# Attention rows: eight pairs of tiles scaled by ScalarE, five by VectorE with one scalar per partition

## The chip, the cores and the metric

The kernel runs on one core of one Trainium2 chip. Its metric is the device time of that core in microseconds (us). Five engines work beside each other: TensorE (PE in the profile; PEld is its weight load), VectorE (DVE), ScalarE (ACT), GpSimd (POOL) and SyncE (SP), each with a queue of its own that it works off in order.

## What is computed

A graph of 3125 nodes and 103125 edges (sorted by destination) goes through four layers: two sums over neighbours, a layer with eight relations, and an attention layer. Only the last one is touched by the change:

```python
alpha = (x_i * att_src).sum(-1) + (x_j * att_dst).sum(-1) + (ef * att_edge).sum(-1)
alpha = jax.nn.leaky_relu(alpha, NEG_SLOPE)
amax = jax.ops.segment_max(alpha, dst, num_segments=N)
e = jnp.exp(alpha - amax[dst])
denom = jax.ops.segment_sum(e, dst, num_segments=N)
alpha = e / (denom[dst] + 1e-16)
msg = x_j * alpha[..., None]
out = jax.ops.segment_sum(msg, dst, num_segments=N)
```

There are H = 4 heads of C = 32 columns each, so every edge has a row `x_j` of 128 numbers and four weights `e`.

## The kernel before

The edges are cut into 806 tiles of 128 edges (one per partition), and the tiles into 31 chunks of K = 26 tiles, which are worked on as 13 pairs, numbered 0 to 12. The attention stage is a pipeline over chunks, and its parts stand in one program per engine, tied together by semaphores alone; the order on each engine is written out by hand.

- **GpSimd** (`gather_rows`, L579 to L593) gathers the rows of the edges' sources from `tab3` in HBM: one indirect DMA per tile (L586), 128 rows of 132 numbers each (128 features and 4 scores) into `xg3[s]`, one of two buffers. It goes two chunks ahead of the weighting: the gathers of chunk i+2 overwrite the rows of chunk i, and wait in six parts (`RELEASE`, of 4, 4, 4, 4, 4 and 6 tiles) until the pairs of chunk i that lie there are weighted (semaphore `s_xw`). Before a chunk it waits for its indices, which ScalarE copies (`s_ixr`).
- **VectorE** (`chunk`, L1355) does for chunk i: `rescale`, then for each pair `tile_pair` (L1326): two one-hot tiles of 128x256 (L1243), then one multiplication (L1334) that weights both tiles of the pair, 128x256 numbers, with the exponents `e_two` broadcast over the 32 columns of a head. Between the pairs stand the steps of the scores of chunk n = i+1: `add_scores` (L1265, waits until all rows of chunk n have landed) behind pair 5, then running maxima, links between tiles, exponents (up to L1318, behind pair 9), and at the end `first_pairs` (L1338): pairs 0, 1 and 2 of chunk n already, once PE has turned a factor (L1341). Two one-hot steps for target scores (`half_onehots`, L1225) stand in front of pairs 3 and 4.
- **ScalarE** (`weights`, L754) copies for each chunk a row of links (L756), waits for the chunk's gathers, copies the next indices (L724), copies 26 small tables (L751) whose places it loads into registers, and takes the exponent (L764).
- **PE** (`chunk`, L1712) adds up each tile with two products (L1721 and L1722), or four where a tile reaches into the next block; before each pair it waits for the pair's rows on `s_xw`. Before pair 4 stands `turn_scores` (L1685), which waits for `add_scores` of the next chunk.

The operands of the weighting are in SBUF and in fp32: `xg3[s]` (rows of 132), `e_two` (one number per tile and head) and `xw3`, the weighted rows.

## Time and profile before

| what | value |
|---|---|
| median of 3 runs | 2979.33 us (2975.68 to 2980.93) |
| the profiled execution | 2980.62 us |
| its span | 2978.8 us |
| busy share of the span | PE 72%, PEld 61%, DVE 54%, ACT 18%, POOL 55% |
| PE clock granted | 0.659 mean, 0.50 in the whole attention stage (1.2 GHz) |
| attention stage | about 1779 to 2936 us from the span's start |

The page has busy times of each engine over the span, the span in 40 slices of 74.5 us (each digit is a busy share in tenths), and the costliest groups of instructions. The share over the whole span is an average over stages; POOL works only in slices 10 to 39. The windows and the timeline of the trace give single stretches. In a timeline a row is one instruction or a run of equal ones, with start, duration, and in brackets how long the engine sat idle before it and what released it. "issue" means that the profile shows nothing that it waited for.

### The profile page before, as it was taken

How to read it: one execution, taken by the hardware profiler on the slowest of the kernel's cores; microseconds unless marked ns; L12 is line 12 of the kernel's file. 1: busy time of each engine (PE TensorE's matmuls, PEld its weight loads, DVE VectorE, ACT ScalarE, POOL GpSimd, SP SyncE). 2: the span in 40 equal slices, each digit the busy share in tenths (PEclk: the TensorE clock that was granted, in tenths of full speed). 3: DMA queues.
4: the chain of work that ended last, by engine and by line, in shares of the span. 5: the costliest groups of instructions: out<-in, count | busy, mean ns of one | idle time of the engine just before them, and what ended most of it. 6: DMA issues, size and time to landing. Idle time of an engine off the chain costs nothing.

```text
span 2978.8 us, 51816 instructions
## 1 busy us (share of the span) xinstructions
PE 2133.5 (72%) x13727; PEld 1824.7 (61%) x13728; DVE 1620.0 (54%) x4446; ACT 534.8 (18%) x1565; POOL 1643.3 (55%) x1623
## 2 busy tenths in 40 slices
PE   2999798976667666666766653777777777777774
PEld 1444487964556655556656643777777777677774
DVE  7999765655434434333433453555555555555556
ACT  3777833321000000000000011111111111111102
POOL 0000000003777777777777737777777777777760
PEclk7999799988676667676666665555555555555555
DMA  3000000016222222222222223222222222222210
GB/s 60 0 0 0 0 1 1 0 43 180 57 58 60 59 59 58 61 58 58 60 59 58 55 75 77 72 71 73 72 74 77 75 72 72 72 71 72 60 43 22
DMA packets 184795, 163.51 MB, mean 55 GB/s; under 512 B 136958, under 2 KB 151019, under 8 KB 184747
## 3 DMA queue, kind: packets, MB, share of 16 engines
q0 software_dynamic: 51584, 107.40, 15.1%
q1 hardware_dynamic: 133163, 55.53, 7.5%
q8 instruction: 24, 0.39, 0.1%
q14 instruction: 24, 0.20, 0.0%
HBM read 146.00 MB, written 16.82 MB: 55 GB/s over the span
## 4 chain that ended last, share of the span: by engine, by line
POOL 40%; PE 23%; issue 18%; DVE 7%; DMA 4%; PEld 3%; ACT 3%; SPq 0%; DVEq 0%; POOLq 0%; ACTq 0%; PEldq 0%
POOL arena L568 22%; POOL arena L586 17%; PE ps L1627 7%; PE ps L1721 6%; PEld ps L1563 3%; PE ps L1563 3%; DMA arena<-tab,idx_two 3%; PE ps L1722 2%; PE ps L1519 1%; PE ps L1602 1%; ACT arena L669 1%; DVE arena L1243 1%; DVE arena L791 1%; DVE arena L1334 1%; ACT arena L641 1%
## 5 line engine op out<-in xcount | busy, mean ns | idle before, releaser
L568 POOL DMA_INDIRECT arena<-tab,idx_two x806 | 775.7, 962 | 955.5 <-issue 949.4
L586 POOL DMA_INDIRECT arena<-tab,idx_two x806 | 865.8, 1074 | 291.0 <-issue 283.4
L1519 PE MATMUL ps<-arena 128*128 128x128 f32 x3224 | 682.3, 385 | 345.0 <-DMA arena<-tab,idx_two 243.6
L1519 PEld LDWEIGHTS ps<-arena 128*128 128x128 f32 x3224 | 603.5, 283 | 424.1 <-issue 424.1
L1721 PE MATMUL ps<-arena 128*128 128x128 f32 x1660 | 639.5, 489 | 96.0 <-DVE ps L1353 48.0
L942 DVE TENSOR_SCALAR arena<-wide,rel 128x256 f32<-128x256 f32 x806 | 252.6, 387 | 559.4 <-PE ps L1519 559.3
L1721 PEld LDWEIGHTS ps<-arena 128*128 128x128 f32 x1660 | 445.2, 328 | 112.3 <-issue 109.5
L1722 PEld LDWEIGHTS ps<-arena 128*128 128x128 f32 x1660 | 453.5, 333 | 0.0
L1722 PE MATMUL ps<-arena 128*128 128x4 f32 x1660 | 354.7, 284 | 0.0
L1627 PE MATMUL ps<-arena 128*128 128x350 bf16 x806 | 265.7, 479 | 20.3 <-ACTq L654 15.4
L1243 DVE TENSOR_SCALAR arena<-wide,rel 128x256 f32<-128x256 f32 x806 | 253.3, 351 | 2.8
L1563 PEld LDWEIGHTS ps<-arena 128*128 128x128 bf16 x3750 | 210.8, 98 | 6.7 <-issue 6.5
L1563 PE MATMUL ps<-arena 128*128 x3750 | 211.4, 220 | 4.9 <-DVEq L1033 4.9
L669 ACT ACTIVATE arena<-ps 128x350 f32 x403 | 197.5, 490 | 77.0 <-PE ps L1630 41.0
L956 DVE TENSOR_TENSOR arena<-Hn 128x1400 bf16<-128x1400 f16 (+1 forms) x217 | 181.0, 834 | 20.3 <-PE ps L1630 5.8
L712 ACT ACTIVATE idx_two<-hidx 128x26 int32 (+1 forms) x31 | 6.8, 224 | 957.1 <-PE ps L1519 957.1
L1334 DVE TENSOR_TENSOR arena<-arena 128x256 f32<-128x256 f32 x403 | 170.0, 422 | 0.0
L1685 PE MATMUL ps<-ident,arena 128*104 128x128 f32 x31 | 14.1, 454 | 204.8 <-DVE arena L1230 181.5
L1265 DVE TENSOR_TENSOR arena<-arena 128x104 f32<-128x104 f32 x31 | 10.6, 342 | 259.4 <-DMA arena<-tab,idx_two 259.4
L724 ACT ACTIVATE idx_two<-idx 128x26 int32 (+1 forms) x31 | 6.9, 224 | 766.3 <-DMA arena<-tab,idx_two 700.4
L1685 PEld LDWEIGHTS ps<-ident,arena 128*104 128x104 f32 x31 | 5.0, 163 | 207.5 <-DVE arena L1230 177.9
L1627 PEld LDWEIGHTS ps<-arena 128*128 128x128 bf16 x806 | 65.4, 118 | 101.6 <-ACT arena L669 45.2
(233 smaller groups left out, 1859.3 us busy)
## 6 DMA issues: line engine op xcount, KB each, us to landing
arena<-tab,idx_two POOLq DMA_INDIRECT x1612, 2.5
arena<-dst_lo_row SPq DMA_DIRECT2D x31, 832.0 KB
tab<-arena SPq DMA_DIRECT2D x25, 512.0 KB, 2.6
arena<-in_edge_attr_dram SPq DMA_DIRECT2D x30, 208.0 KB
arena<-in_dst_dram SPq DMA_DIRECT2D x4, 338.0 KB
...
```

What stands on the lines that cost most here:

```text
L568: pool.indirect_dma_start(out=xg[:, k, :], out_offset=None, in_=tab2, in_offset=bass.IndirectOffsetOnAxis(ap=idx_two[:, s, k:k + 1], axis= ...
L586: pool.indirect_dma_start(out=xg3[s][:, k, :], out_offset=None, in_=tab3, in_offset=bass.IndirectOffsetOnAxis(ap=idx_two[:, s, k:k + 1], a ...
L669: act.activation(count[:, :, bass.ds(base, W)], ps[:, (p % 8) * BK:(p % 8) * BK + HI * W].rearrange("p (w b) -> p b w", b=HI), ACT.Copy).t ...
L942: dve.tensor_scalar(oh[:, k, :], wide[:, :], rel[:, bass.ds(i * K + k, 1)], None, ALU.is_equal).then_inc(r.oh, 1)
L956: dve.tensor_tensor(pair_oh[q], wide_pair[:, :, 0:n], code16[:, bass.ds(i * K + 4 * q, n)].unsqueeze(1).broadcast_to([P, HI * W, n]), ALU. ...
L1243: dve.tensor_scalar(oh3[:, k, :], wide[:, :], rel[:, bass.ds(i * K + k, 1)], None, ALU.is_equal).then_inc(main.oh, 1)
L1334: dve.tensor_tensor(xw3[:, two, :].rearrange("p k (h c) -> p k h c", c=C), xg3[s][:, two, 0:D].rearrange("p k (h c) -> p k h c", c=C), e[: ...
L1519: return pe.matmul(acc[:, bass.ds(b * P + w * P, P)], one, xg[:, k, :], start=False, stop=False, skip_group_check=True)
L1563: last = pe.matmul(acc[:, o:o + P], slabs[h][:, c:c + P], parts[:, m, bass.ds(row, P)], start=False, stop=False, skip_group_check=True)
L1627: pe.matmul(ps[:, bank:bank + HI * W], src_oh[k // 4][:, :, k % 4], pair_oh[k // 4][:, :, k % 4], start=(k % 2 == 0), stop=False)
L1721: pe.matmul(acc[:, bass.ds(b * P + w * P, P)], one, xw3[:, k, :], start=False, stop=False, skip_group_check=True)
L1722: return pe.matmul(ps[:, bass.ds(b * H + (LIVE * P + w * H), H)], one, e[:, k, :], start=False, stop=False, skip_group_check=True)
```

## The change

Pairs 3 to 10 are weighted by ScalarE: a new `weigh` issues eight activations per pair (two tiles times four heads), each a copy of 128x32 numbers with the exponent of that tile and head as its scale, one number per partition. Pairs 0, 1, 2, 11 and 12 stay on VectorE, but in place of one 128x256 multiplication there are eight `tensor_scalar` operations of 128x32. ScalarE's program is put in another order: `copy_targets` is cut into halves that stand between the pairs it weighs, and it weighs pairs of chunk n-1 while it prepares chunk n. A second semaphore `s_xa` counts the pairs weighted by ScalarE; PE and GpSimd wait for it too, and PE waits on the one-hots' own count for those pairs. The one-hots stay on VectorE for all pairs.

```diff
+BY_SCALAR = (3, 4, 5, 6, 7, 8, 9, 10)
+BY_VECTOR = tuple(p for p in range(PAIRS) if p not in BY_SCALAR)
...
                 for part in RELEASE:
-                    pool.wait_ge(s_xw, PAIRS * i + part[1] // 2)
+                    pairs = part[1] // 2
+                    pool.wait_ge(s_xw, len(BY_VECTOR) * i + sum(p < pairs for p in BY_VECTOR))
+                    pool.wait_ge(s_xa, len(BY_SCALAR) * i + sum(p < pairs for p in BY_SCALAR))
...
+            def weigh(i, s, j, p):
+
+                act.wait_ge(s_exp, i + 1)
+                act.wait_ge(s_xg[s], 16 * K * (j + 1))
+                act.wait_ge(main.mm, mm(1) + K * i + 2 * p + 2)
+                for k in (2 * p, 2 * p + 1):
+                    for h in range(H):
+                        c = slice(h * C, (h + 1) * C)
+                        last = act.activation(xw3[:, k, c], xg3[s][:, k, c], ACT.Copy, scale=e_two[:, s, h * K + k:h * K + k + 1])
+                last.then_inc(s_xa, 1)
+
+            def weights(n, s, j, more=True, weighing=None):
...
+                    if weighing is not None:
+                        weigh(*weighing, 3 + q)
+                    if more:
+                        copy_targets(n + 2, q)
+                if weighing is not None:
+                    weigh(*weighing, 5)
+                act.activation(brk2[:, :, :, 1:K + 1], lfb[:, :, bass.ds(n * K, K)].unsqueeze(2).broadcast_to([1, 2, H, K]),
                                ACT.Copy).then_inc(s_d0, 1)
                 if more:
                     act.wait_ge(s_xg[s], 16 * K * (j + 1))
...
+                    next_indices(n + 2, s)
+                if weighing is not None:
+                    for p in BY_SCALAR[3:]:
+                        weigh(*weighing, p)
...
-                two = slice(2 * p, 2 * p + 2)
-                e = e_two[:, s, 0:RG].rearrange("p (h k) -> p k h", k=K)
-                dve.tensor_tensor(xw3[:, two, :].rearrange("p k (h c) -> p k h c", c=C),
-                                  xg3[s][:, two, 0:D].rearrange("p k (h c) -> p k h c", c=C),
-                                  e[:, two, :].unsqueeze(3).broadcast_to([P, 2, H, C]), ALU.mult).then_inc(s_xw, 1)
+                if p in BY_SCALAR:
+                    return
+                for k in (2 * p, 2 * p + 1):
+                    for h in range(H):
+                        c = slice(h * C, (h + 1) * C)
+                        last = dve.tensor_scalar(xw3[:, k, c], xg3[s][:, k, c], e_two[:, s, h * K + k:h * K + k + 1], None, ALU.mult)
+                last.then_inc(s_xw, 1)
...
-                        pe.wait_ge(s_xw, K + PAIRS * i + k // 2 + 1)
+                        p = k // 2
+                        if p in BY_SCALAR:
+                            pe.wait_ge(main.oh, mm(1) + K * i + k + 2)
+                            pe.wait_ge(s_xa, len(BY_SCALAR) * (i + 2) + BY_SCALAR.index(p) + 1)
+                        else:
+                            pe.wait_ge(s_xw, len(BY_VECTOR) * (i + 2) + BY_VECTOR.index(p) + 1)
```

On VectorE, inside the loop over chunks, from the one-hots of pair 10 to the copy of the factor ahead of pair 0 of the next chunk (L1243 makes one-hots, L1334 weights a pair, L1341 copies the factor). Before:

```order
L1243 TENSOR_SCALAR arena<-wide,rel 128x256
L1334 TENSOR_TENSOR arena<-arena 128x256
L1322 REGISTER_ALU
L1243 ISA [waits main_tile_added]
L1243 TENSOR_SCALAR arena<-wide,rel 128x256
L1324 TENSOR_SCALAR base_row<-wide,rel 1x128
L1328 REGISTER_ALU
L1243 ISA [waits main_tile_added]
L1243 TENSOR_SCALAR arena<-wide,rel 128x256
L1243 ISA
L1243 TENSOR_SCALAR arena<-wide,rel 128x256
L1334 TENSOR_TENSOR arena<-arena 128x256
```

The same place in the changed kernel, where L1270 makes the one-hots, L1351 is the former L1324, and L1364 is the new weighting:

```order
L1270 TENSOR_SCALAR arena<-wide,rel 128x256
L1349 REGISTER_ALU
L1270 ISA [waits main_tile_added]
L1270 TENSOR_SCALAR arena<-wide,rel 128x256
L1351 TENSOR_SCALAR base_row<-wide,rel 1x128
L1355 REGISTER_ALU
L1270 ISA [waits main_tile_added]
L1270 TENSOR_SCALAR arena<-wide,rel 128x256
L1270 ISA
L1270 TENSOR_SCALAR arena<-wide,rel 128x256
L1364 TENSOR_SCALAR arena<-arena 128x32 x8
```

The multiplication of pair 10 is gone from VectorE, and where one `TENSOR_TENSOR` closed pair 11, eight `TENSOR_SCALAR` follow the two one-hots; pairs 12, 0, 1 and 2 look alike.

On ScalarE, inside the loop, before: the row of links, the wait for the gathers, the indices, then the first tables (L751).

```order
L756 ACT_TABLE_LOAD
L756 ACTIVATE level<-lfb 1x8x26
L759 ISA
L724 ISA [waits rows_gathered0]
L724 ACTIVATE idx_two<-idx 128x26
L745 ISA
L745 TENSOR_LOAD b_row
L749 ISA
L751 ISA [waits half_picked]
L751 ACTIVATE picked<-sdst 128x24
```

In the changed kernel the same steps (L778 the row of links, L729 the indices), with pair 5 ahead of them and pairs 6 and 7 behind (L766 weighs):

```order
L762 REGISTER_ALU [waits rows_gathered0,weights_ready]
L766 ACTIVATE arena<-arena 128x32 [waits main_tile_added]
L766 ACTIVATE arena<-arena 128x32 x7
L778 ISA
L778 ACTIVATE level<-lfb 1x8x26
L729 ISA [waits rows_gathered1]
L729 ACTIVATE idx_two<-idx 128x26
L762 REGISTER_ALU [waits rows_gathered0,weights_ready]
L766 ACTIVATE arena<-arena 128x32 [waits main_tile_added]
L766 ACTIVATE arena<-arena 128x32 x7
L762 REGISTER_ALU [waits rows_gathered0,weights_ready]
```

The tables now come ahead of pairs 4 and 5, the wait for the gathers stands behind pair 5, and between the indices and the exponent stand five weighted pairs.

## Rows read from the trace of the kernel before

**Rows 1.** Window, attention: busy us (count) of PE, PEld, DVE, ACT, POOL; clock, DMA, GB/s.
```profile
2000.00:2200.00 200.00, 152.80 (x815) 148.87 (x814) 114.84 (x379) 25.97 (x163) 155.67 (x146) 0.50 0.28 73
```

**Rows 2.** Groups, 1900 to 2850 us: busy, mean ns | idle before, releaser.
```profile
L586 POOL DMA_INDIRECT arena<-tab,idx_two x687 | 742.0, 1080 | 209.5 <-issue 201.8 <-DVE arena L1334 7.6
...
L1334 DVE TENSOR_TENSOR arena<-arena 128x256 f32<-128x256 f32 x344 | 145.3, 422 | 0.0
```

**Rows 3.** Timeline, one chunk: waits of DVE, PE and ACT; the exponent.
```profile
2389.41 0.34 DVE L1265 TENSOR_TENSOR arena<-arena 128x104 f32<-128x104 f32 x1 [8.56 <-DMA arena<-tab,idx_two]
...
2390.20 0.46 PE L1685 MATMUL ps<-ident,arena 128*104 128x128 f32 x1 [6.00 <-DVE arena L1230]
...
2397.04 0.79 PE L1721 MATMUL ps<-arena 128*128 128x128 f32 x2 [0.66 <-DVE arena L1334]
...
2400.37 0.29 ACT L764 ACTIVATE arena<-arena 128x108 f32<-128x108 f32 x1 [3.71 <-DVE arena L1318]
```

**Rows 4.** Timeline, relations stage: POOL beside a looped run of one-hots on DVE.
```profile
940.30 4.17 DVE L942 TENSOR_SCALAR arena<-wide,rel 128x256 f32<-128x256 f32 x13 [7.49 <-PE ps L1519]
...
940.91 0.95 POOL L568 DMA_INDIRECT arena<-tab,idx_two  x1 [0.30 <-issue]
```

**Rows 5.** Timeline, start of the relations stage: the first gather and 26 one-hots.
```profile
708.47 6.92 DVE L942 TENSOR_SCALAR arena<-wide,rel 128x256 f32<-128x256 f32 x26 [0.18 <-DVE arena L1124]
...
712.52 3.85 POOL L568 DMA_INDIRECT arena<-tab,idx_two  x1 [710.09 <-issue]
```

**Rows 6.** Timeline, the same chunk: gathers that took longer, and DVE beside the first.
```profile
2391.79 1.70 POOL L586 DMA_INDIRECT arena<-tab,idx_two  x1 [0.30 <-issue]
...
2397.55 1.97 POOL L586 DMA_INDIRECT arena<-tab,idx_two  x1 [0.30 <-issue]
...
2401.08 1.24 POOL L586 DMA_INDIRECT arena<-tab,idx_two  x1 [0.31 <-issue]
2402.62 1.59 POOL L586 DMA_INDIRECT arena<-tab,idx_two  x1 [0.30 <-issue]
...
2391.74 0.59 DVE L1243 TENSOR_SCALAR arena<-wide,rel 128x256 f32<-128x256 f32 x2
2392.24 0.42 DVE L1334 TENSOR_TENSOR arena<-arena 128x256 f32<-128x256 f32 x1
```

**Rows 7.** Timeline, an earlier chunk: pairs 11 and 12 without a gap, one gather.
```profile
1934.03 2.67 POOL L586 DMA_INDIRECT arena<-tab,idx_two  x1 [0.30 <-issue]
...
1934.09 0.60 DVE L1243 TENSOR_SCALAR arena<-wide,rel 128x256 f32<-128x256 f32 x2
...
1935.47 0.41 DVE L1334 TENSOR_TENSOR arena<-arena 128x256 f32<-128x256 f32 x1
```

**Rows 8.** Short operations of DVE: groups by form, and two rows of the timeline.
```profile
L795 DVE TENSOR_SCALAR att_wide<-ones,att 128x128 f32<-128x128 f32 x4 | 1.1, 286 | 0.1
...
L795 DVE TENSOR_SCALAR att<-head,att 128x4 f32<-128x4 f32 x3 | 0.7, 230 | 1.1 <-DMA dst_lo_row<-arena 1.0
...
2399.93 0.15 DVE L1315 TENSOR_TENSOR arena<-arena 1x4 f32<-1x4 f32 x1
2400.01 0.25 DVE L1318 TENSOR_TENSOR arena<-arena 128x104 f32<-128x104 f32 x1
```

**Rows 9.** Runs of short activations: table copies, and a copy with scale and bias.
```profile
2395.07 1.59 ACT L751 ACTIVATE picked<-sdst 128x24 bf16 x13 [2.79 <-issue]
...
2944.38 3.57 ACT L623 ACTIVATE arena<-arena,st 128x128 f32<-128x128 f32 x9 [0.59 <-DVEq L788]
```

**Rows 10.** Timeline: pairs 0 to 2 of the next chunk, a gather beside them.
```profile
2406.83 0.16 DVE L1341 COPY arena<-ps 128x4 f32<-128x4 f32 x1 [3.45 <-PE ps L1710]
...
2408.26 0.47 DVE L1334 TENSOR_TENSOR arena<-arena 128x256 f32<-128x256 f32 x1
...
2408.27 0.95 POOL L586 DMA_INDIRECT arena<-tab,idx_two  x1 [0.30 <-issue]
...
2411.27 0.30 DVE L1351 TENSOR_TENSOR ps<-ps,arena 128x128 f32 x1 [0.78 <-issue]
```

40 lines of the change are left out of this document (20 added, 20 removed).

## Prediction

> **What bounds the kernel now.** I read the windows of the attention stage first. POOL is busy for 155.67 of 200 us there, which looks like 78% [rows 1]. The groups say what the rest is: 687 gathers in 950 us have 742.0 us of busy time and 209.5 us of idle time ahead of them, 201.8 of it "issue" [rows 2]. The two add up to all of the 950 us. POOL never waits for data; a gather costs 1.080 us and the 0.305 us behind it, and 26 of them make 36.0 us per chunk. That is the period of the stage. The other engines wait once per chunk for POOL's last gather: VectorE 8.56 us at `add_scores` and PE 6.00 us behind it [rows 3]. PE's clock was granted at 0.50 throughout (1.2 GHz), and nothing here hangs on it [rows 1].
>
> So the question is not how fast the rows are weighted, but what the change does to the 1.080 us of a gather. An undisturbed gather takes 0.95 us [rows 4], a pace of 1.25 us with the issue; 26 of them would be 32.5 us. The stage loses 26 x (1.080 - 0.947) = 3.5 us per chunk to longer gathers. In the chunk I read they are few and long: 1.70, 1.97, 1.24 and 1.59 us [rows 6], and they stand beside VectorE's bursts. The first one shows the pattern: two one-hots start at 2391.74, the multiplication behind them ends at 2392.66, and the gather ends at 2393.49, which is 0.83 us after it. In an earlier chunk pairs 11 and 12 stand without a gap from 1934.09 to 1935.88, and the gather that began at 1934.03 ends at 1936.70, again 0.82 us after the last of them [rows 7]. My reading: some 0.13 us after its start (0.95 - 0.82) a gather needs something that VectorE holds, and if it meets a run of overlapping operations headed by one-hots it gets it only when the run is over. A run of 26 one-hots at the start of the relations stage, 0.26 us apart, fits: the gather that began in it took 3.85 us, and ended 0.98 us after the run [rows 5]. Two rows limit the reading. A gather that starts with the multiplication at 2408.26 is not longer [rows 10], so a multiplication with two tensors need not stop it. And in the loop of the relations stage, where one-hots stand a little further apart (13 in 4.17 us, some 0.32 each), the gather takes 0.95 us beside them [rows 4].
>
> **The change, part by part.** ScalarE gets 64 activations of 128x32 per chunk. Runs of short activations bound their pace: 13 table copies in 1.59 us, (1.59 - 0.21) / 12 = 0.115 us each, from below, and nine copies of 128x128 with scale and bias in 3.57 us, (3.57 - 0.48) / 8 = 0.386 us, from above [rows 9]. I take 0.22, between the ends, as the new ones are as short as the first and have a scale like the second: 1.8 us per pair and 14 us per chunk (7 to 25). Pages: the Trainium skill ("ScalarE: Activation LUTs", What ACT_TABLE_LOAD costs) puts an activation with immediates at 186 ns plus 0.833 ns per column, 93 ns more for a scale per partition, with some 93 ns of overlap; the estimate for 32 columns is 0.21 us, and the sum would not change.
>
> Where do these lie? Behind the wait for the gathers (at 2389.4) stand the indices and pairs 6 to 10, done at about 2389.6 + 9 = 2398.6. PE comes to pair 6 at 2397.04 [rows 3] and wants pair 6 by then: ScalarE has it at 2391.4. The exponent waits for VectorE at 2400.37 with 3.71 us of idle time ahead of it already [rows 3]; it is not late. At the upper end of the pace (25 us) it would be some 5 us late, and PE would lose part of its 6.00 us. Pairs 3, 4 and 5 have the whole rest of the period. The indices that POOL needs are copied right behind the gathers' landing as before, a whole chunk ahead of their use. I cost ScalarE's part at nothing; the cover is the waiting time of PE and VectorE. POOL's six additional waits per chunk are on pairs weighted some 10 us before; cost nothing (up to 0.05 us each, 0.3 per chunk, as the gap between two gathers is 0.30 us across a wait and without one).
>
> VectorE loses 13 multiplications per chunk of 422 ns [rows 2], which overlap their neighbours and take some 0.33 us each of its time, and gains 40 operations of 128x32. Their price is worked out from the one-hots: two take 0.60 us, so they stand 0.60 - 0.34 = 0.26 us apart [rows 7]; a column costs (286 - 230) / 124 = 0.45 ns [rows 8], so 224 fewer take off 0.10. That gives 0.158 us apart, 1.26 us for a pair's eight. The bounds are 0.08 (two tiny operations without such a scalar start 0.08 us apart) and 0.23 (a tiny one with it, alone) [rows 8]. As work this is small: the stretch of pairs 0 to 2 grows by 24 x 0.158 - 3 x 0.33 = 2.8 us, of which VectorE has 0.78 idle ahead of the next rescaling [rows 10]; PE starts the next chunk 2.0 us later and takes them from its 6.00 us.
>
> As runs of operations of one kind it is not small. Pairs 11 and 12 become four one-hots and 16 short operations without a multiplication of two tensors among them: with the 0.19 us of `other` ahead, 0.19 + 2 x (0.50 + 1.26) = 3.7 us. Pairs 0 to 2 become 0.27 + 1.26 + 2 x 1.76 = 5.05 us. A gather asks every 1.25 us, so each run is met; the first request that falls into it comes 0.63 us after its start on the mean, and waits 3.7 - 0.63 = 3.1 and 5.05 - 0.63 = 4.4 us. Against these 7.5 us stand what the same stretches cost now, 1.24 + 1.59 - 2 x 0.95 = 0.93 us [rows 6], and nothing beside pairs 0 to 2 in that chunk [rows 10]. In front of the chain's other pairs the bursts lose their multiplication: the two long gathers of 1.70 and 1.97 us shrink by 0.33 us each, -0.7 us. The one-hots of pairs 3 to 5 and the target one-hots stay about as they are. The sum is 7.5 - 0.9 - 0.7 = +5.9 us per chunk. Chunks 0 to 28 run beside gathers: 29 x 5.9 = +171 us. On the profiled execution's 2980.6 (its span and 1.8 us around it, 1.3 above the median) that gives 3152, and 3150 on the median's scale. With the bounds of the short operation: 0.08 us gives runs of 2.5 and 3.2 us, +2.8 per chunk, 3060; 0.23 us gives 4.9 and 7.0, +9 per chunk, 3240.
>
> **The rivals.** *Each wait ends with one operation, not with the run.* Then a short operation costs a gather 0.1 us on the mean, seven gathers fall into the two runs, 0.7 to 0.9 us, about what the stretches cost now; what stays is the -0.7 us of the multiplications, times 29: -20 us, 2959. If the short operations leave POOL alone altogether, the gathers lose another 0.6 us per chunk: 2942. For it speaks that one gather beside a multiplication and those beside the looped one-hots are not longer [rows 4, 10]; against it that waits of 1.7 to 2.9 us stand in the trace, over six operations [rows 7] and over eleven [rows 5]. This is the case on the other side; it decides if the gap between two short operations is enough for POOL. The Trainium skill ("SBUF — State Buffer", Who interferes with whom) says that a `tensor_scalar` that uses both of VectorE's ports and GpSimd exclude each other for one whole instruction, while a `tensor_tensor` does not hinder the writing of descriptors. Its first half, taken alone, is this rival; both halves agree with the gather beside the multiplication [rows 10]; the gather of 2.67 us waited longer than any one instruction [rows 7]. *The runs break at each pair,* since the one-hots' register steps leave a gap: five runs of 1.76 us, 5 x (1.76 - 0.63) = 5.7, less 1.6: +4 per chunk, 3095; breaking in some chunks only, 3050. *VectorE or ScalarE becomes the bound:* PE's 6.00 us must be used up, which takes 0.32 us per short operation on VectorE, or 0.39 per activation and more; beyond that each 0.1 us of an operation costs 2.4 us per chunk, 70 us. With POOL slower that cover grows, so it hardly adds to the forecast.
>
> **How the numbers follow.** Whole runs hold POOL: 0.50, 3150, its own range 3060 to 3240. Runs that break at pairs or now and then: 0.18, 3030 to 3110. One operation at a time, or none: 0.25, 2940 to 2965. Another bound: 0.03, 3050. No change because gains and losses cancel: 0.04. A measurement of this kernel tells about 0.2% (6 us) from no change. Faster: 0.25; same 0.05; slower 0.70. The predicted time is that of the first case, 3150. The range leaves out little on either side: 2945 to 3220.
>
> **What would show it.** Right: in the attention stage the mean of a gather rises from 1.080 to about 1.30 us, with two gathers per chunk of 3.5 to 5.5 us, each ending 0.8 us after the end of a run of short operations; the period goes from 36.0 to 42 us, and VectorE's wait for the gathers stays at 8 us or more. The first rival: no gather over 2 us, a mean of 1.05 or less. Break at pairs: waits up to 1.8 us, five per chunk. The short operation's pace is read from a run of eight (1.3 us), the activation's likewise (1.8 us). I am wrong at the root if POOL shows waits for ScalarE's pairs, or if VectorE no longer waits for the gathers at `add_scores`.

## The result, and the profile after

The changed kernel takes 2942.14 us (2941.88 to 2942.6, 4 runs) beside 2977.51 us (2971.27 to 2980.93, 4 runs) for the kernel before: ratio 0.9887, 95% interval [0.9873, 0.9901]. It is 1.1% faster; the forecast was 3150 us, range 2945 to 3220. The profiled execution has a span of 2940.4 us. In the attention stage PE's granted clock is 0.50 (1.2 GHz) as before.

From the page of the kernel after, the engines and the queue for instructions; below, the groups that changed (line, engine, operation, count | busy, mean ns | idle before). Lines are those of the kernel after, where L591 is the gather (L586 before) and L1270 the one-hot (L1243).

```profile
PE 2153.7 (73%) x13722; PEld 1836.0 (62%) x13728; DVE 1680.4 (57%) x5283; ACT 933.7 (32%) x3536; POOL 1599.5 (54%) x1623
...
q14 instruction: 93, 0.76, 0.1%
```

The groups of the attention stage, 1900 to 2850 us, beside [rows 2]:

```profile
L591 POOL DMA_INDIRECT arena<-tab,idx_two x714 | 729.6, 1022 | 221.9 <-issue 207.3 <-ACT arena L766 7.9 <-DVE arena L1364 6.7
...
L766 ACT ACTIVATE arena<-arena 128x32 f32<-128x32 f32 x1784 | 388.4, 305 | 3.9 <-ACT arena L788 2.0 <-PE ps L1751 0.4
...
L1364 DVE TENSOR_SCALAR arena<-arena 128x32 f32<-128x32 f32 x1104 | 178.2, 260 | 0.0
```

Busy and idle time of the gathers still fill the whole stretch: 729.6 + 221.9 = 951.5 of 950 us. POOL is still the bound. But a gather now takes 1.022 us instead of 1.080 [rows 2]. I read every kernel below by three numbers from this one row. **Loss** is what gathers take above an undisturbed one, 26 x (mean - 0.945) us per chunk; here 26 x 0.077 = 2.00, before 3.51. **Gap** is idle time by count, 221.9 / 714 = 0.311 us, before 0.305. **Period** is 26 x (busy + idle) / count: 26 x 951.5 / 714 = 34.65 us per chunk, before 36.01. Over 29 chunks 1.36 us less is 39 us; the runs say 35.

The waits of the same stretch (engine, line, releaser: us in total, times, longest):

```profile
POOL arena L591 <- issue: 207.3, 666, 1.8
PE ps L1750 <- DVE ps L1382: 140.7, 28, 7.0
...
DVE ps L1380 <- issue: 47.9, 28, 3.5
DVE arena L1292 <- DMA arena<-tab,idx_two: 47.2, 27, 3.5
...
POOL arena L591 <- ACT arena L766: 7.9, 26, 0.3
```

VectorE's wait for the gathers at `add_scores` was 8.56 us in the chunk read before [rows 3]; now it is 47.2 / 27 = 1.7 us. The chunk has hardly any slack left on VectorE: from pair 11 to pair 12 it went from 0.86 to 1.69 us, and ahead of the rescaling (L1380) stands a new idle time without a releaser.

The timeline of one chunk shows how gathers and short operations stand to each other. VectorE, pairs 1 and 2 and the end of the chunk (start, us, operation, [idle before]):

```profile
2387.43 0.61 DVE L1270 TENSOR_SCALAR arena<-wide,rel 128x256 f32<-128x256 f32 x2
2387.95 1.25 DVE L1364 TENSOR_SCALAR arena<-arena 128x32 f32<-128x32 f32 x8
2389.12 0.61 DVE L1270 TENSOR_SCALAR arena<-wide,rel 128x256 f32<-128x256 f32 x2
2389.64 1.25 DVE L1364 TENSOR_SCALAR arena<-arena 128x32 f32<-128x32 f32 x8
...
2395.07 0.30 DVE L1380 TENSOR_TENSOR ps<-ps,arena 128x128 f32 x1 [3.37 <-issue]
```

POOL in the same time:

```profile
2387.46 1.41 POOL L591 DMA_INDIRECT arena<-tab,idx_two  x1 [0.30 <-issue]
2389.17 1.39 POOL L591 DMA_INDIRECT arena<-tab,idx_two  x1 [0.30 <-issue]
2390.86 1.23 POOL L591 DMA_INDIRECT arena<-tab,idx_two  x1 [0.30 <-issue]
2392.40 0.94 POOL L591 DMA_INDIRECT arena<-tab,idx_two  x1 [0.30 <-issue]
```

The first gather ends at 2388.87, 0.83 us after the two one-hots (2388.04), and the second at 2390.56, again 0.83 us after its two (2389.73). The eight short operations behind them run on, and do not hold these two. With its mean of 0.26 us, a short operation starts (1.25 - 0.26) / 7 = 0.141 us after the one before; that mean contains some that a gather stretched, and the single starts in the trace lie 0.146 us apart.

ScalarE beside it:

```profile
2400.02 1.57 ACT L755 ACTIVATE picked<-sdst 128x24 bf16 x13 [16.71 <-PE ps L1702]
2401.49 1.79 ACT L766 ACTIVATE arena<-arena 128x32 f32<-128x32 f32 x8
2404.74 1.57 ACT L755 ACTIVATE picked<-sdst 128x24 bf16 x13 [1.46 <-issue]
2406.22 1.79 ACT L766 ACTIVATE arena<-arena 128x32 f32<-128x32 f32 x8
...
2408.29 8.57 ACT L766 ACTIVATE arena<-arena 128x32 f32<-128x32 f32 x40
```

An activation stands (8.57 - 0.30) / 39 = 0.212 us behind the last. The order is worth a look: after pair 3, ScalarE waits 16.71 us for PE before its first table copy, and pairs 4 and 5 stand behind that wait. In the chunk shown the indices and pairs 6 to 10 come at 2408, some 6 us after the gathers have landed.

### The profile page after: what moved, and what is told of

Same layout as the page of the kernel before. It is cut to its first block, busy times and chain, and to the rows that moved or that the text cites. A ratio compares the mean times of both kernels' runs of the same rounds, so it can differ in the third digit from the quotient of the medians.

```text
span 2940.4 us, 55459 instructions
## 1 busy us (share of the span) xinstructions
PE 2153.7 (73%) x13722; PEld 1836.0 (62%) x13728; DVE 1680.4 (57%) x5283; ACT 933.7 (32%) x3536; POOL 1599.5 (54%) x1623
## 4 chain that ended last, share of the span: by engine, by line
POOL 36%; PE 22%; issue 19%; DVE 8%; ACT 5%; DMA 4%; PEld 4%; SPq 0%; ACTq 0%; POOLq 0%; DVEq 0%; PEldq 0%
POOL arena L571 22%; POOL arena L591 14%; PE ps L1656 7%; PE ps L1750 5%; PEld ps L1592 4%; PE ps L1592 3%; DMA arena<-tab,idx_two 3%; DVE arena L1364 2%; ACT arena L766 2%; PE ps L1751 2%; PE ps L1548 1%; ACT arena L674 1%; PE ps L1631 1%; DVE arena L1270 1%; DVE arena L817 1%
## 5 line engine op out<-in xcount | busy, mean ns | idle before, releaser
L571 POOL DMA_INDIRECT arena<-tab,idx_two x806 | 775.6, 962 | 956.6 <-issue 950.2
L591 POOL DMA_INDIRECT arena<-tab,idx_two x806 | 822.2, 1020 | 294.1 <-issue 278.8
L1548 PE MATMUL ps<-arena 128*128 128x128 f32 x3224 | 692.6, 390 | 333.9 <-DMA arena<-tab,idx_two 233.2
L1750 PE MATMUL ps<-arena 128*128 128x128 f32 x1660 | 643.0, 491 | 220.0 <-DVE ps L1382 153.8
L766 ACT ACTIVATE arena<-arena 128x32 f32<-128x32 f32 x1984 | 431.7, 305 | 4.5 <-ACT arena L788 2.5
L1270 DVE TENSOR_SCALAR arena<-wide,rel 128x256 f32<-128x256 f32 x806 | 252.7, 354 | 2.6
L755 ACT ACTIVATE picked<-sdst 128x24 bf16 x754 | 90.9, 207 | 499.1 <-PE ps L1702 457.5
L1364 DVE TENSOR_SCALAR arena<-arena 128x32 f32<-128x32 f32 x1240 | 199.4, 259 | 0.0
L640 ACT ACTIVATE arena<-arena 128x1536 bf16 x50 | 74.2, 1483 | 137.6 <-PE ps L1592 136.2
L1065 DVE CAST arena<-arena 128x1664 bf16<-128x1664 uint8 x50 | 51.3, 1026 | 97.0 <-PE ps L1592 96.8
```

The costliest lines, as they stand in the source:

```text
L571: pool.indirect_dma_start(out=xg[:, k, :], out_offset=None, in_=tab2, in_offset=bass.IndirectOffsetOnAxis(ap=idx_two[:, s, k:k + 1], axis= ...
L591: pool.indirect_dma_start(out=xg3[s][:, k, :], out_offset=None, in_=tab3, in_offset=bass.IndirectOffsetOnAxis(ap=idx_two[:, s, k:k + 1], a ...
L766: last = act.activation(xw3[:, k, c], xg3[s][:, k, c], ACT.Copy, scale=e_two[:, s, h * K + k:h * K + k + 1])
L1270: dve.tensor_scalar(oh3[:, k, :], wide[:, :], rel[:, bass.ds(i * K + k, 1)], None, ALU.is_equal).then_inc(main.oh, 1)
L1364: last = dve.tensor_scalar(xw3[:, k, c], xg3[s][:, k, c], e_two[:, s, h * K + k:h * K + k + 1], None, ALU.mult)
L1548: return pe.matmul(acc[:, bass.ds(b * P + w * P, P)], one, xg[:, k, :], start=False, stop=False, skip_group_check=True)
```

## The experiments

The kernels before and after and eighteen others in one table, from the gather's row of 1900 to 2850 us. Each ratio is to runs of the kernel before that were made beside it. e4, e5, e6 and e8 leave out part of the weighting, so their output lacks it: they price work and are no candidates. A "tiny" operation is one of 128x1 on a scratch tile.

| kernel | mean gather | loss | gap | period | ratio to before, 95% |
|---|---|---|---|---|---|
| before | 1.080 | 3.51 | 0.305 | 36.01 | 1 |
| e1, before, five pairs split | 1.077 | 3.43 | 0.305 | 35.92 | 1.0009 [0.9999, 1.0019] |
| e3, before, one-hots by tensor_tensor | 1.073 | 3.33 | 0.305 | 35.83 | 0.9982 [0.9973, 0.9992] |
| e4, before, hardly any weighting | 0.999 | 1.39 | 0.305 | 33.88 | 0.9797 [0.9781, 0.9813] |
| **after** | 1.022 | 2.00 | 0.311 | 34.65 | 0.9887 [0.9873, 0.9901] |
| e2, ScalarE's part alone | 0.985 | 1.04 | 0.305 | 33.53 | 0.9766 [0.9750, 0.9783] |
| e10, e2 with 40 empty instructions | 0.987 | 1.10 | 0.305 | 33.59 | 0.9785 [0.9769, 0.9801] |
| e11, e2 with halved one-hots | 1.050 | 2.72 | 0.305 | 35.21 | 0.9928 [0.9911, 0.9944] |
| f1, e2 in another ScalarE order | 0.985 | 1.03 | 0.305 | 33.53 | 0.9759 [0.9743, 0.9775] |
| e7, ScalarE takes pairs 3 to 12 | 0.983 | 1.00 | 0.305 | 33.49 | 0.9766 [0.9749, 0.9782] |
| e5, after, one long operation a pair | 0.970 | 0.66 | 0.305 | 33.15 | 0.9725 [0.9708, 0.9741] |
| e6, after, four operations a pair | 0.973 | 0.72 | 0.305 | 33.21 | 0.9733 [0.9717, 0.9749] |
| e8, after, five pairs hardly weighted | 0.968 | 0.61 | 0.305 | 33.10 | 0.9715 [0.9699, 0.9732] |
| e9, after, interleaved | 0.999 | 1.40 | 0.331 | 34.58 | 0.9867 [0.9850, 0.9883] |
| e12, after, two tiny operations a pair | 0.975 | 0.77 | 0.374 | 35.06 | 0.9910 [0.9894, 0.9927] |
| f4, after in another ScalarE order | 1.014 | 1.79 | 0.305 | 34.28 | 0.9825 [0.9809, 0.9842] |
| f3, e9 in that order | 0.997 | 1.34 | 0.305 | 33.84 | 0.9802 [0.9786, 0.9818] |
| f2, e12 in that order | 0.972 | 0.72 | 0.308 | 33.30 | 0.9740 [0.9723, 0.9756] |
| g1, f4, one tiny operation a pair | 0.993 | 1.26 | 0.305 | 33.75 | 0.9781 [0.9765, 0.9798] |
| g2, f4, four tiny operations a pair | 0.976 | 0.80 | 0.349 | 34.43 | 0.9853 [0.9837, 0.9870] |

### Each half of the change alone

**e1**, the kernel before with the split of the five pairs only:

```diff
 tile_pair(i, s, p), ahead of the multiplication:
+                if p in (0, 1, 2, 11, 12):
+                    for k in (2 * p, 2 * p + 1):
+                        for h in range(H):
+                            c = slice(h * C, (h + 1) * C)
+                            last = dve.tensor_scalar(xw3[:, k, c], xg3[s][:, k, c], e_two[:, s, h * K + k:h * K + k + 1], None, ALU.mult)
+                    last.then_inc(s_xw, 1)
+                    return
```

> The kernel before with one edit: pairs 0, 1, 2, 11 and 12 are weighted by eight 128x32 operations of VectorE each; all other pairs keep their one multiplication, and ScalarE weighs nothing. Theory A (a gather that meets a pair of one-hots waits until that pair is over, and also through a 128x256 multiplication behind it, while a short operation behind it lets the gather in; so the gain comes from pairs that lose the multiplication): the long gathers of 1.7 and 2.0 us at pairs 7 and 9 stay, the stretches of pairs 11, 12 and 0 to 2 cost about what they did (1.3 us per chunk); mean gather 1.06 to 1.08 us, time 2960 to 2980. Rival B (the gain of the change came from splitting into short operations): mean gather near 1.02 us, 2945 or less. The forecast's theory (short runs hold the gather to their end): 3100 or more.

**e2**, the kernel after with the whole multiplication kept for the five pairs (in `tile_pair` only; ScalarE as changed):

```diff
-                for k in (2 * p, 2 * p + 1):
...
-                        last = dve.tensor_scalar(xw3[:, k, c], ...)
-                last.then_inc(s_xw, 1)
+                two = slice(2 * p, 2 * p + 2)
...
+                dve.tensor_tensor(xw3[:, two, :]..., xg3[s][:, two, 0:D]..., e[:, two, :]..., ALU.mult).then_inc(s_xw, 1)
```

> The changed kernel with one part undone: ScalarE weighs pairs 3 to 10 as in the change, but pairs 0, 1, 2, 11 and 12 keep the one 128x256 multiplication on VectorE. Theory A: nearly all of the gain is here; the gathers at pairs 6 to 10 wait 0.33 us less each, the others as before: mean gather 1.02 to 1.04 us, 2940 to 2955. Rival B (splitting brings it): 2970 or more. In the gather's timeline A wants some gathers that end 0.82 us after a multiplication of pairs 11, 12, 0, 1 or 2, and none that do so elsewhere.

Measured: e1 1.0009, e2 0.9766. So the forecast's loss does not exist: in the kernel before, 40 short operations in place of five multiplications change nothing. This is a net; what it is made of comes below. The gain is ScalarE's part, 2.3% (70 us by 0.0234 x 2980), and the split gives back half of it in the kernel after (33.53 to 34.65 us per chunk, 32 us). That the split costs nothing in one kernel and 32 us in the other is what the rest is about.

### What holds a gather

**e3**, the kernel before with the one-hots by an operation of two tensors:

```diff
-                dve.tensor_scalar(oh3[:, k, :], wide[:, :], rel[:, bass.ds(i * K + k, 1)], None,
+                dve.tensor_tensor(oh3[:, k, :], wide[:, :], rel[:, bass.ds(i * K + k, 1)].broadcast_to([P, 256]),
```

> The kernel before with one edit: the one-hots of the attention stage are made by a tensor_tensor comparison of two tensors in SBUF (the second one broadcast from one number per partition) instead of a tensor_scalar; same result. If it is the tensor_scalar form that starts a wait of the gather (theory A), the waits nearly vanish: mean gather 0.95 to 0.98 us, period near 32.5 us, time 2870 to 2900. Rival C (any operation of VectorE that reads two tensors in SBUF stops a gather just as well, the waits follow VectorE's business): mean gather stays at 1.05 us or more, and as the one-hots take longer, 2975 or more. VectorE's own work grows by 26 times some 0.07 us per chunk, which its 8.56 us of waiting takes.

The loss is 3.33 instead of 3.51. One gather of e3 in the timeline:

```profile
1894.47 2.38 POOL L586 DMA_INDIRECT arena<-tab,idx_two  x1 [0.30 <-issue]
```

VectorE in the same time:

```profile
1894.44 0.25 DVE L1318 TENSOR_TENSOR arena<-arena 128x104 f32<-128x104 f32 x1
1894.62 0.74 DVE L1243 TENSOR_TENSOR arena<-wide,rel 128x256 f32<-128x256 f32 x2
1895.29 0.41 DVE L1334 TENSOR_TENSOR arena<-arena 128x256 f32<-128x256 f32 x1
1895.62 0.41 DVE L1243 TENSOR_TENSOR arena<-wide,rel 128x256 f32<-128x256 f32 x1
1895.96 0.27 DVE L1324 TENSOR_SCALAR base_row<-wide,rel 1x128 f32<-1x128 f32 x1
```

The gather ends at 1896.85, 0.82 us after the last one-hot of two tensors (1896.03): held over four operations, not one of which is a tensor_scalar. The kind of the operation does not decide. The Trainium skill ("SBUF — State Buffer", Who interferes with whom) has a tensor_scalar on both ports exclude GpSimd and a tensor_tensor not hinder descriptors, but contend with what GpSimd reads. The wait above goes against the reading of the prediction, that a gather only has to write; the runs do not tell whether it is held at a read.

**e11**, e2 with each 128x256 one-hot as two of 128x128:

```diff
-                dve.tensor_scalar(oh3[:, k, :], wide[:, :], rel[:, bass.ds(i * K + k, 1)], None,
+                dve.tensor_scalar(oh3[:, k, 0:P], wide[:, 0:P], rel[:, bass.ds(i * K + k, 1)], None, ALU.is_equal)
+                dve.tensor_scalar(oh3[:, k, P:2 * P], wide[:, P:2 * P], rel[:, bass.ds(i * K + k, 1)], None,
```

> The kernel with ScalarE's part alone, with every one-hot of the attention stage made in two operations of 128x128 in place of one of 128x256. If shorter operations let a gather in (theory A3), a pair of one-hots, now four operations of 0.18 us, holds it for less than 0.3 us: loss from 1.05 to 0.5 to 0.8 us per chunk, 2890 to 2905. Rival (operations of 128x128 still stand as one run, now 0.8 us long): loss 1.3 to 1.6, 2920 or more.

The loss goes up from 1.04 to 2.72 us. A gather of e11:

```profile
1857.61 1.96 POOL L591 DMA_INDIRECT arena<-tab,idx_two  x1 [0.30 <-issue]
```

VectorE beside it:

```profile
1857.90 0.26 DVE L1270 TENSOR_SCALAR arena<-wide,rel 128x128 f32<-128x128 f32 x1
1858.08 0.28 DVE L1271 TENSOR_SCALAR arena<-wide,rel 128x128 f32<-128x128 f32 x1
1858.27 0.28 DVE L1270 TENSOR_SCALAR arena<-wide,rel 128x128 f32<-128x128 f32 x1
1858.47 0.28 DVE L1271 TENSOR_SCALAR arena<-wide,rel 128x128 f32<-128x128 f32 x1
```

It ends at 1859.57, 0.82 us after the fourth (1858.75): operations of 128 columns, 0.19 us apart, held this gather to the end of their run.

**e4**, the kernel before with each weighting cut to one column:

```diff
-                dve.tensor_tensor(xw3[:, two, :]..., xg3[s][:, two, 0:D]..., e[:, two, :]..., ALU.mult).then_inc(s_xw, 1)
+                dve.tensor_tensor(xw3[:, two, 0:1], xg3[s][:, two, 0:1], e[:, two, 0:1], ALU.mult).then_inc(s_xw, 1)
```

> The kernel before, with the weighting of all 13 pairs left out but for one column of each tile (128x2 numbers per pair), so the output lacks the weighted rows; everything else stays. Theory A: only pairs of one-hots are left to stop a gather, 13 per chunk of 0.6 us, as in the changed kernel at pairs 3 to 10 and without the long run of pairs 0 to 2: mean gather 0.99 to 1.01 us, 2920 to 2935. Rival (the waits belong to the one-hots alone and the multiplication adds nothing): mean gather 1.06 us or more, 2970.

**e8**, **e5** and **e6**, the kernel after with the five pairs' rows weighted by a one-column operation, by one tensor_scalar of 128x256, and by four of 128x64 (one scalar for two heads):

```diff
 e8
+                dve.tensor_tensor(xw3[:, two, 0:1], xg3[s][:, two, 0:1], e[:, two, 0:1], ALU.mult).then_inc(s_xw, 1)
 e5
+                dve.tensor_scalar(xw3[:, two, :], xg3[s][:, two, 0:D], e_two[:, s, 2 * p:2 * p + 1], None, ALU.mult).then_inc(s_xw, 1)
 e6
-                    for h in range(H):
-                        c = slice(h * C, (h + 1) * C)
+                    for h in range(0, H, 2):
+                        c = slice(h * C, (h + 2) * C)
```

> The changed kernel with the weighting of pairs 0, 1, 2, 11 and 12 left out but for one column of each tile (one operation of 128x2). What remains to stop a gather are the one-hots. It prices the weighting that VectorE still does. Theory A2: loss 0.8 to 1.0 us per chunk, 2895 to 2905, so the 40 short operations cost the changed kernel some 40 us and the five multiplications in their place 5 to 10. Rival (the short operations cost nothing, the one-hots all): 2940.

> The changed kernel with the eight short operations of pairs 0, 1, 2, 11 and 12 replaced by one tensor_scalar of 128x256 per pair, with one scalar per partition for the whole pair, so the four heads' weights are left out there. Theory A2 (a gather that meets VectorE's long operations in SBUF waits until their run is over, of whichever form they are; short ones of 128x32 let it in): the long operation behaves like the multiplication it stands for, loss near the 1.05 us per chunk of the kernel in which only ScalarE's part is made, 2905 to 2925. The forecast's theory, narrowed to long operations (a run of tensor_scalar operations is never left, so pairs 0 to 2 are one run of 2.2 us): mean gather 1.02 us or more, 2940 or more.

> The changed kernel with four operations of 128x64 in place of eight of 128x32 for each pair on VectorE (two heads share a weight, so the heads' own weights are left out there). It tells size from count. If what costs in the changed kernel is that the pair period of VectorE (1.69 us) catches one gather per pair, a period of 1.1 us breaks that, and the loss falls from 2.0 to 1.0 to 1.5 us per chunk: 2905 to 2930. If the loading of instructions at the end of VectorE's loop costs time (3.3 us idle in every second chunk in the changed kernel, 0.8 before), 20 instructions fewer per chunk may end it, with about 27 instruction transfers on that queue in place of 93. Rival (any split is as dear as eight): 2940.

e4 is 0.9797: the weighting as a whole costs the kernel before 2.1 us per chunk of lost gather time, though every engine but POOL had slack. e8 tells about what the five pairs' form can be worth from the kernel after: 0.9715. e5 and e6 are nearly there, 0.9725 and 0.9733. So neither a long tensor_scalar nor a medium one is dear; only eight short ones are. (e5's operations of 256 columns can hold: the gather at 1924.27 takes 1.96 us and ends 0.13 us after a run of six that started 0.18 us behind it. Most are not met, and no gather that reached its point of 0.13 us within one of them was longer for it.) A gather of e6:

```profile
2390.63 1.51 POOL L591 DMA_INDIRECT arena<-tab,idx_two  x1 [0.30 <-issue]
```

VectorE beside it:

```profile
2390.70 0.60 DVE L1270 TENSOR_SCALAR arena<-wide,rel 128x256 f32<-128x256 f32 x2
2391.22 0.94 DVE L1364 TENSOR_SCALAR arena<-arena 128x64 f32<-128x64 f32 x4
```

It ends at 2392.14, 0.84 us after the one-hots (2391.30), with the 128x64 operations still running. Operations of 64 columns let a gather in, those of 128 can hold it over their run; what lies between wasn't tried.

Two things in the traces limit this. First, the hold does not always last to the end of a run. In the kernel before a gather was let in between the one-hots and the multiplication:

```profile
2390.40 1.09 POOL L586 DMA_INDIRECT arena<-tab,idx_two  x1 [0.30 <-issue]
...
2390.06 0.61 DVE L1243 TENSOR_SCALAR arena<-wide,rel 128x256 f32<-128x256 f32 x2
2390.58 0.42 DVE L1334 TENSOR_TENSOR arena<-arena 128x256 f32<-128x256 f32 x1
```

It ends at 2391.49, 0.82 us after the one-hots (2390.67), while the multiplication runs on to 2391.00. Of the 198 gathers over 0.97 us in that stretch, 104 end so after the last wide operation of a run, and these make 2.79 of the 3.51 us lost per chunk; 40 end so after a wide operation inside one.

Second, a gather that short operations let in can still be held. Two gathers in a row of the kernel after, beside VectorE:

```profile
2311.97 1.36 POOL L591 DMA_INDIRECT arena<-tab,idx_two  x1 [0.30 <-issue]
2313.64 0.96 POOL L591 DMA_INDIRECT arena<-tab,idx_two  x1 [0.30 <-issue]
...
2311.42 1.24 DVE L1364 TENSOR_SCALAR arena<-arena 128x32 f32<-128x32 f32 x8
2312.58 0.60 DVE L1270 TENSOR_SCALAR arena<-wide,rel 128x256 f32<-128x256 f32 x2
2313.11 1.49 DVE L1364 TENSOR_SCALAR arena<-arena 128x32 f32<-128x32 f32 x8
```

Each starts 0.53 to 0.55 us into a run of eight. Behind the first run come the next one-hots, and its gather ends at 2313.33, 0.15 us after them (2313.18). Behind the second VectorE has a gap, and the gather takes 0.96 us (the run beside it is 0.25 us longer and ends with it: VectorE waits too). All 17 gathers in this place with a gap behind took 0.96 to 0.97 us; of 20 with one-hots behind, 19 took 1.35 to 1.41 us. So it is not the short operations alone that hold them. In all, 22 gathers of the kernel after end 0.15 us after such one-hots, 0.31 of its 2.00 us per chunk. e1 has 37 of them, 0.47 us per chunk: its loss stays at 3.43 although five multiplications are gone. In the kernel before, one-hots that start 0.4 to 0.7 us behind a gather, with no short operations ahead of them, held none. What a gather needs at this second point is open.

### What the split costs in the kernel after

Three candidates: the code of the loop on VectorE (837 more instructions in the trace, the q14 transfers 24 to 93), the order of work on ScalarE, and the spacing of VectorE's pairs.

**e10**, e2 with 40 empty instructions in each chunk, behind pair 5 and ahead of the wait for the gathers:

```diff
+                for _ in range(40):
+                    dve.sem_inc(s_pad, 1)
```

> The kernel with ScalarE's part alone (multiplications kept on VectorE), plus 40 semaphore increments per chunk on VectorE's queue in front of its wait for the gathers, which lengthen the loop's program and nothing else that is waited for. It prices the loading of instructions at the loop's end by itself: expected are about 90 transfers on the instruction queue in place of 27 and 3.3 us idle ahead of every second rescaling in place of 0.8. If POOL is the bound the time stays within 5 us of 2910. Rival (this loading, not the gathers' waits, is what the split costs): 32 us more, 2942.

The queue for instructions on e10's page:

```profile
q14 instruction: 93, 0.76, 0.1%
```

VectorE's wait ahead of the rescaling in e10, from the waits of 1900 to 2850 us:

```profile
DVE ps L1381 <- issue: 49.6, 23, 3.9
```

The first of these rows in e2:

```profile
q14 instruction: 27, 0.22, 0.0%
```

And the second:

```profile
DVE ps L1380 <- issue: 9.2, 18, 0.8
```

Forty instructions that do nothing bring the whole effect: 93 transfers on the instruction queue and an idle time of 3 to 4 us ahead of the rescaling, in every second chunk, where the loop's end stands. That fits the loading of instructions: the trace of e10 has 13 idle times of over 3 us there, and each ends within 0.2 us of a transfer on that queue. Its price is small while VectorE has slack: 33.59 instead of 33.53 us per chunk, 0.9785 against 0.9766 with intervals that overlap. It isn't the 32 us.

**e9**, the kernel after with each one-hot followed by its own four short operations, and **e12**, the kernel after with two tiny operations behind each of the five pairs:

```diff
 e9, in the loop over k, behind the one-hot
-                if p in BY_SCALAR:
-                    return
-                for k in (2 * p, 2 * p + 1):
+                    if p not in BY_SCALAR:
                         for h in range(H):
...
+                if p not in BY_SCALAR:
+                    last.then_inc(s_xw, 1)
 e12, behind last.then_inc(s_xw, 1)
+                for x in range(2):
+                    dve.tensor_scalar(split_tmp[:, 2 * p + x:2 * p + x + 1], part[:, 0:1], 1.0, None, ALU.mult)
```

> The changed kernel with the same 40 short operations, in another order: in pairs 0, 1, 2, 11 and 12 each one-hot is followed by its tile's four short operations, so two one-hots never stand side by side there. Same count, same pair period of 1.7 us. Theory A3 (short operations let a gather in, and what costs is that each pair catches one gather for the length of its two one-hots, 0.45 us): a caught gather now waits for one one-hot only, 0.2 us or less, loss 1.0 to 1.4 us per chunk, 2905 to 2925. Rival (the short operations themselves stop the gathers): loss stays at 2.0, 2940.

> The changed kernel plus two operations of one column behind each pair's eight short ones, on a scratch tile. They do nothing but move the pair period of VectorE from 1.69 to 1.9 to 2.0 us, away from the 1.71 us that a gather caught once per pair takes from start to start (1.41 and 0.30). If this meeting of periods costs the time (theory A3), fewer gathers are caught though VectorE does more: loss 1.2 to 1.6 us per chunk, 2915 to 2930. Rival (each pair costs what it costs, at any period): loss 2.0 or more, 2940 to 2950.

Both bring the loss down, to 1.40 and 0.77, and neither is faster: 0.9867 and 0.9910. The waits of e12:

```profile
POOL arena L591 <- issue: 217.9, 676, 2.0
...
POOL arena L591 <- ACT arena L766: 43.9, 24, 4.8
```

POOL now waits up to 4.8 us for ScalarE to have read the rows of a pair before it can gather over them. That is the order seen above: pairs 4 and 5 behind copies that wait for PE. The next four kernels take that away, with pairs 3, 4 and 5 all ahead of both copies:

```diff
 weights(), as in the kernel after
-                for q in range(2):
-                    if weighing is not None:
-                        weigh(*weighing, 3 + q)
-                    if more:
-                        copy_targets(n + 2, q)
-                if weighing is not None:
-                    weigh(*weighing, 5)
+                if weighing is not None:
+                    for p in BY_SCALAR[:3]:
+                        weigh(*weighing, p)
+                if more:
+                    for q in range(2):
+                        copy_targets(n + 2, q)
```

The expectation of f1 describes by mistake the order that the kernel after has already, and those of f2 to f4 differ in which of pairs 3 to 5 they name; the diff is what ran, in all four.

> The kernel in which only the scalar engine's part of the change is made (e2: pairs 3 to 10 on ScalarE, the five others by one whole multiplication each on VectorE), with ScalarE weighing pair 3 before the first table copy, pair 4 between the two and pair 5 behind them, instead of all of 4 and 5 late. e2 took 2910 us, POOL never waited for ScalarE in it, and its loss per chunk was 1.05 us, all from gathers caught by VectorE. If gathers alone set the time there, nothing moves: 2905 to 2915 us. If ScalarE's place in the row counted hiddenly, 2895 to 2905. It is also the candidate for the best correct version.

> The kernel after with two tiny extra operations per pair (e12: loss from caught gathers only 0.78 us per chunk, but POOL's mean idle per gather 0.373 instead of 0.301 us, its waits for ScalarE's weighted pairs 43.9 us in 24), and ScalarE's pairs 3 and 4 weighed before the table copies. Theory A, ScalarE's late pairs are the second bound of the kernel after: the waits for ScalarE go, idle per gather falls back to 0.30, the loss stays near 0.8, so the period is 32.5 + 0.8 + 0 to 0.3 = 33.3 to 33.6 us per chunk and the time 2900 to 2915 us. Theory B, VectorE's chain of 26 pairs' halves and the instruction loading at the loop's end is the second bound: POOL's idle stays at 0.36 to 0.37 behind another engine, the period stays at 35.0, 2945 to 2955 us.

> The kernel after with each pair's one-hots and four short operations in turn (e9: caught loss 1.44 us per chunk, idle per gather 0.328, 34.6 us per chunk, 2940 us), and ScalarE's pairs 3 and 4 weighed before the table copies. Theory A, ScalarE's late pairs: idle back to 0.301, loss 1.0 to 1.5, period 33.5 to 34.0, 2908 to 2925 us. Theory B, VectorE's chain: idle stays above 0.32 and the period at 34.6, 2938 to 2944 us.

> The kernel after itself with ScalarE's pairs 3 and 4 weighed before the table copies and nothing else changed. Its POOL waits for ScalarE sum to only 7.9 us in the 950 us window, its idle per gather is 0.307 and its caught loss 2.0 us per chunk. If gathers caught by the meeting of the two rhythms set its time, taking the ScalarE waits away gives back at most 26 x 0.006 = 0.16 us per chunk: 2935 to 2943 us. If the 34.6 us per chunk that it shares with e9 is a bound of ScalarE's late pairs and the caught gathers only fill the slack, it falls to the period of f2: 2900 to 2915 us.

f2 against e12, the same row:

```profile
POOL arena L591 <- ACT arena L766: 5.9, 13, 1.3
```

The gap falls from 0.374 to 0.308 us and the ratio from 0.9910 to 0.9740, 1.7% by an order alone; f3 against e9 0.9802 to 0.9867. In e2, where the chunk has slack, the same edit does nothing (f1). In the kernel after (f4) it gives 10.6 us between the medians, 18 us by the ratios, whose intervals do not touch, and 0.37 us per chunk (11 us) by the rows. Neither end of f4's expectation was it: ScalarE's order is a third of the 1.12 us per chunk between e2 and the kernel after, and two thirds stay as loss, 1.79 against 1.04.

f2 is also the kernel after with *more* work on VectorE, and faster than f4 by 27 us in the same comparison. The tiny operations change the spacing of the pairs; g1 and g2 ask how that works, with one and four tiny operations instead of two:

```diff
 g1
-                for x in range(2):
+                for x in range(1):
 g2
-                for x in range(2):
+                for x in range(4):
```

> f4 (the kernel after with pairs 3, 4 and 5 weighed ahead of both table copies; loss from caught gathers 1.82 us per chunk) with one tiny operation behind each of the five pairs that VectorE weights, where f2 had two (loss near 0.8). A tiny operation lengthens a pair by 0.06 us: 1.70 us from pair to pair in f4, 1.76 here, 1.82 in f2. Theory, a meeting of rhythms: a caught gather is let go 0.53 to 0.59 us after the pair's first one-hot starts, and the next one is at its waiting point 0.82 + 0.30 + 0.13 = 1.25 us later, 1.78 to 1.84 us after that start. With 1.70 or 1.76 between pairs the next one-hots have begun and catch it too; with 1.82 it just passes. So one tiny operation should win nothing: loss 1.7 to 2.2 us, ratio to before within 0.003 of f4's 0.9825. Rival, the gain of f2 grows smoothly with the work added: loss near 1.3, half way to f2, ratio about 0.978.

> f4 with four tiny operations behind each of the five pairs: 1.94 us from pair to pair. Meeting of rhythms: the gather behind a caught one passes ahead of the next one-hots by 0.1 us or more, so the loss stays where f2 has it, 0.7 to 1.0 us per chunk, ratio 0.973 to 0.977, though VectorE does 0.24 us more per pair than in f4. Rival, f2's gain was of its exact spacing alone or its extra work already costs: loss or VectorE's chain brings the time back over 0.980.

The median distance between two of the five pairs on VectorE (starts of their one-hots in the timeline of 1820 to 2900 us) against the loss:

| kernel | e8 | e5 | e2 | e6 | f4 | g1 | f2 | g2 |
|---|---|---|---|---|---|---|---|---|
| pair to pair, us | 0.63 | 0.85 | 0.90 | 1.22 | 1.70 | 1.76 | 1.86 | 1.96 |
| loss, us per chunk | 0.61 | 0.66 | 1.04 | 0.72 | 1.79 | 1.26 | 0.72 | 0.80 |

A gather that meets two one-hots takes about 1.40 us, and with the 0.305 us behind it the pace of such gathers is 1.71 us: at 1.70 us from pair to pair, each pair's one-hots meet the next gather, as the two rows at 2387.46 and 2389.17 show. The loss has its peak there and falls on both sides. Only the upper side (f4, g1, f2, g2) differs by nothing but tiny operations; e8, e5, e2 and e6 also have other operations in the pair, so for them it is not shown that the distance lowers the loss. And the tiny operations do a second thing: they stand between the short ones and the next one-hots. The gathers that end 0.15 us after such one-hots are 27 in f4 (0.36 us per chunk) and one in f2; of those that start beside the fifth short operation, 35 in f2, none took over 1.02 us. So about a third of f2's gain over f4 (1.07 us per chunk) is this, and most of the rest is fewer gathers met by one-hots at their start. But g1 was expected to win nothing, as a threshold at 1.78 us asked for, and won half of f2's gain (1.26, 0.9781): the threshold falls, the rival's smooth course holds for g1. In its trace the gathers beside the fifth short operation come in both kinds, 12 of up to 1.01 us and 10 of about 1.40. The rule by which single gathers are met is open, as is why e2 loses more than e5 at nearly the same distance.

g2 keeps the low loss, 0.80, as expected, and still goes back to 0.9853:

```profile
DVE ps L1381 <- issue: 72.4, 28, 5.6
POOL arena L591 <- ACT arena L766: 38.2, 23, 4.3
...
DVE arena L1291 <- DMA arena<-tab,idx_two: 6.0, 1, 6.0
```

VectorE waits for the gathers once in 28 chunks: its own chain is the bound now, longer than f2's by ten tiny operations of 0.06 us per chunk and by more instruction loading (72.4 us against 49.7), and POOL waits behind it.

### A better kernel

**e7** gives ScalarE pairs 11 and 12 too, and keeps the whole multiplication for pairs 0 to 2:

```diff
-BY_SCALAR = (3, 4, 5, 6, 7, 8, 9, 10)
+BY_SCALAR = (3, 4, 5, 6, 7, 8, 9, 10, 11, 12)
...
-                            pe.wait_ge(main.oh, mm(1) + K * i + k + 2)
+                            pe.wait_ge(main.oh, mm(1) + K * i + k + 2 + (1 if chain and p > 10 else 0))
```

> ScalarE weighs pairs 3 to 12, VectorE pairs 0, 1 and 2 with one multiplication each. Two multiplications fewer on VectorE: by theory A2 the loss falls a little below 1.05 us per chunk, 2895 to 2910. But ScalarE has 80 activations of 0.21 us and takes the exponent only after pair 12, some 17.5 us after the gathers have landed, where PE wants it at about 16. Rival (ScalarE becomes the bound): VectorE's wait for the gathers near 0 and 2930 or more.

It takes 0.9766 like e2. Of the kernels that compute everything, the best four, e2, f1, e7 and f2 have intervals that overlap, and lie some 1.2 to 1.5% below the kernel after. f2 has the lowest median ratio (0.9740, 2904.51 us) by operations that do nothing; I would keep f1, in which ScalarE's order is right and the multiplication whole. e8, which leaves nearly all the weighting of the five pairs out, lies only some 0.45% below f1; as the place of the operations counts too, that is no strict bound on what another form can bring.

## Why the prediction was wrong

- **POOL is the bound, by its gathers and the gap behind them.** Right: busy and idle sum to the whole stretch before and after, and through the eighteen runs 29 x the change of the period gives the change of time within 6 us.
- **A gather is held some 0.13 us after its start and ends 0.82 us after it is let go.** Right for most of the long gathers (0.82 to 0.84 us), but not the whole: others are held later and end 0.13 to 0.15 us after the wide operations (2311.97 in the kernel after, 1924.27 in e5).
- **Whole runs of short operations hold POOL to their end** (+7.5 us per chunk, the 5.05 and 3.7 us runs). This step failed. The longest gather of the kernel after between 1900 and 2850 us takes 1.70 us; the loss in all is 2.00 us. I took runs seen of 256-column operations [rows 5, 7] to runs of 32-column ones, judging by the gap between starts (0.158 us is closer together than 0.26). What decides is how wide the operations are: runs of 128 columns can hold (e11), 64 and 32 do not by themselves (e6, the kernel after). e1 measures the exchange by itself: 35.92 - 36.01 = -0.1 us per chunk, where the sum had 7.5 - 0.9 = +6.6. (The upper bound's longer run is 0.27 + 1.84 + 2 x 2.34 = 6.8 us by the sum's own terms and not 7.0, and the second of the "two tiny operations" of the lower bound has 104 columns; neither changes the outcome.)
- **Kinds of operation.** The forecast tied the run's hold to one-hots as its head and let multiplications of two tensors break it, by the one gather of [rows 10]. e3 shows that two-tensor one-hots can hold a gather too, with nearly the same loss (3.33 us).
- **The multiplications that leave VectorE: -0.7 us per chunk.** Right in sign and too small: e2 gives 3.51 - 1.04 = -2.5. I counted two gathers of one chunk [rows 6], where the mean of the stretch loses 3.5 over all 26.
- **Short operation 0.158 us apart, activation 0.22.** Measured 0.141 to 0.146 and 0.212; both near, neither matters. The estimate for the activation from the Trainium skill's figures ("ScalarE: Activation LUTs", What ACT_TABLE_LOAD costs), 0.21 us, agrees.
- **ScalarE costs nothing, cover is waiting time.** Right for e2 (f1 moves its work and gains nothing). Wrong for the kernel after: the pairs 4 and 5 are not "whole rest of the period" early, since they queue behind copies that wait 17 us for PE. It costs 0.37 us per chunk there (f4), as VectorE's chain has used the slack. I called both bounds safe separately (0.03 for another bound) and did not add them.
- **POOL's waits cost nothing, up to 0.05 us each.** Measured 7.9 us in 26 waits, 0.30 each, which is the gap it has anyway. But the gap is 0.006 us longer on the mean, with single ones of up to 1.8 us put down to "issue", and f4's order takes that away: 26 x 0.006 = 0.16 us per chunk. The bound of 0.05 us for each wait failed, the 0.3 per chunk held.
- **The rivals.** The rival with short operations that leave POOL alone named 2942 us, and 2942.14 was measured, but its sum isn't what happened: it has -0.7 and -0.6 us; the runs have -2.5 for the multiplications, and +1.1 for spacing and order, which no rival had. That the two numbers agree is luck. Its mechanism, that the gap between short operations is enough for POOL, is right for the short operations; that each wait ends with one operation is not, as waits over four wide ones in e3 and e11 show.
- **What would show it.** "VectorE's wait for the gathers stays at 8 us or more" failed (1.7), and the mean of a gather under 1.05 with none over 2 us pointed to the first rival, as written.
